# Two attentions: sigma by ScalarE's square root, the next layer norm inside the units, qkv in the drain, and queries of two heads per product

## What was changed

In the first attention ScalarE computes sigma by its square root in place of GpSimd's power, with a one-element square root and a one-element exponential issued ahead of them. ScalarE's and VectorE's parts of `heads0` are put in another order: exp(-nf) before the copies of kT, the rounding of the queries after four of these, the values last. The layer norm of the next sequence goes from the drain into the last units, its qkv products and bias sums into the drain. GpSimd's last gathers no longer stand ahead of sigma, and the embeddings of sequences 1 to 3 all come after the first `heads0`. In the second attention one product of 128 columns makes the queries of two heads, where the weights had each head's 64 columns twice; ScalarE and VectorE take the two halves of the result apart, so a sequence has 16 products for 20.

```diff
+    DRAIN_QKV = (7, 6, 0, 1)
+    KT_EARLY = 4
...
-        wq1 = wd_t[:, 0:1024]
+        wq1 = wd_t[:, 0:512]
+        QP = H // 2
+        NP1 = QP + H + TPB
...
                 m = a.mem
                 for s in range(UNITS):
+                    if early_ln is not None and s == UNITS - 7:
+                        rstd_step(early_ln, b + 1, TPB)
                     pool.wait_ge(a.rc, b * UNITS + s + 1)
                     if s >= 3:
                         pool.wait_ge(a.tr, b * UNITS + s - 2)
...
-            def powers0(b):
-                rstd_step(lnB, b, TPB)
-                if isinstance(b, int) and b == 0:
-                    gather(EARLY_GATHERS, 2 * NT)
-                pool.wait_ge(sig2, b + 1)
-                nc.gpsimd.tensor_tensor(st0[:, 2], st0[:, 1], phalf[:].rearrange("p (j h) -> p j h", j=TPB),
-                                        ALU.pow).then_inc(sigma, 1)
-
-            powers0(0)
+            rstd_step(lnB, 0, TPB)
+            gather(EARLY_GATHERS, 2 * NT)
             with pool.Fori(0, B - 1) as b:
-                normalise(a0, b)
-                powers0(b + 1)
+                normalise(a0, b, lnB)
             normalise(a0, B - 1)
             rstd_step(lnC, 0, TPB)
             nc.gpsimd.iota(iota_u[:], [[1, NU], [0, 2]], base=0, channel_multiplier=0,
...
+                    if s == UNITS - 2 and early_ln is not None:
+                        copy_xnT(early_ln, b + 1)
                     if tail is not None:
...
+            def copy_kT(b, n):
+                act.wait_ge(augT_ps, b * 2 * H + n + 1)
+                nc.scalar.copy(mB.kT[:, 0, n, :], bank[n % 4][:, :]).then_inc(augT_act, 1)
+
             def heads0(b):
 
                 act.wait_ge(qkv_sb, b * TPB + TPB)
                 nc.scalar.square(k2, k4).then_inc(squares, 1)
                 nc.scalar.copy(ka[:, :, :, 0:DH0], k4)
+                nc.scalar.activation(table_out[:, 0:1], ones[0:1, 0:1], ACT.Sqrt)
                 act.wait_ge(dev_rdy, b + 1)
                 nc.scalar.square(dev2, dev).then_inc(squares, 1)
                 nc.scalar.square(q2, q4).then_inc(squares, 1)
                 act.drain()
                 act.wait_ge(k_aug_rdy, b + 1)
+                nc.scalar.copy(k_st[:, half(0), :, 0, :].bitcast(F32R), k_aug[:, half(0)].unsqueeze(2).to_broadcast(both)).then_inc(st_hi, 1)
+                act.wait_ge(sig2, b + 1)
+                nc.scalar.activation(st0[:, 2], st0[:, 1], ACT.Sqrt).then_inc(sigma, 1)
+                nc.scalar.copy(k_st[:, half(1), :, 0, :].bitcast(F32R), k_aug[:, half(1)].unsqueeze(2).to_broadcast(both)).then_inc(st_hi, 1)
+                nc.scalar.activation(table_out[:, 1:2], ones[0:1, 0:1], ACT.Exp)
+                act.wait_ge(nf, b + 1)
+                nc.scalar.activation(st0[:, 6], st0[:, 5], ACT.Exp, scale=-1.0).then_inc(enf, 1)
+                for n in range(KT_EARLY):
+                    copy_kT(b, n)
+                act.wait_ge(aug, b + 1)
                 for q in range(2):
-                    nc.scalar.copy(k_st[:, half(q), :, 0, :].bitcast(F32R), k_aug[:, half(q)].unsqueeze(2).to_broadcast(both)).then_inc(st_hi, 1)
+                    nc.scalar.copy(q_st[:, half(q), 0:2, :].bitcast(F32R), q_aug[:, half(q)].unsqueeze(2).to_broadcast(both)).then_inc(st_hi, 1)
+                for n in range(KT_EARLY, H):
+                    copy_kT(b, n)
                 act.wait_ge(v_zero, 1)
                 for a in range(HPG):
                     last = nc.scalar.copy(mB.v[:, :, a:H:HPG, a * AUG:a * AUG + DH0],
                                           qkv0[:, :, 2 * D:].rearrange("p j (g a d) -> p j g a d", a=HPG, d=DH0)[:, :, :, a, :])
                 last.then_inc(v0_hi, 1)
-                for n in range(H):
-                    act.wait_ge(augT_ps, b * 2 * H + n + 1)
-                    nc.scalar.copy(mB.kT[:, 0, n, :], bank[n % 4][:, :]).then_inc(augT_act, 1)
-                    if n == 3:
-                        act.wait_ge(nf, b + 1)
-                        nc.scalar.activation(st0[:, 6], st0[:, 5], ACT.Exp, scale=-1.0).then_inc(enf, 1)
-                act.wait_ge(aug, b + 1)
-                for q in range(2):
-                    nc.scalar.copy(q_st[:, half(q), 0:2, :].bitcast(F32R), q_aug[:, half(q)].unsqueeze(2).to_broadcast(both)).then_inc(st_hi, 1)
                 for n in range(0, H, 2):
                     act.wait_ge(augT_ps, b * 2 * H + H + n + 1)
                     nc.scalar.copy(mB.qT[:, n, :], bank[n % 4][:, :]).then_inc(augT_act, 1)
 
+            act.wait_ge(consts, 1)
             copy_xnT(lnB, 0)
             for n in range(2):
                 act.wait_ge(kw_ps, n + 1)
...
-                attention(a0, b, lnB)
+                attention(a0, b, early_ln=lnB)
...
 
             def heads1(b):
 
-                for n in range(2 * H + TPB):
-                    act.wait_ge(p1_ps, b * (2 * H + TPB) + n + 1)
+                for n in range(NP1):
+                    act.wait_ge(p1_ps, b * NP1 + n + 1)
                     src = bank[n % 4][:, :]
-                    if n < H:
-                        nc.scalar.mul(mD.qT[:, n, :], src, a1.scale).then_inc(p1_hi, 1)
-                    elif n < 2 * H:
-                        nc.scalar.copy(mD.kT[:, 0, n - H, :], src).then_inc(p1_hi, 1)
+                    if n < QP:
+                        nc.scalar.mul(mD.qT[0:DH1, 2 * n, :], src[0:DH1, :], a1.scale)
+                        nc.scalar.mul(mD.qT[DH1:P, 2 * n + 1, :], src[DH1:P, :], a1.scale).then_inc(p1_hi, 1)
+                    elif n < QP + H:
+                        nc.scalar.copy(mD.kT[:, 0, n - QP, :], src).then_inc(p1_hi, 1)
                     else:
...
+                    if drained is not None:
+                        drained(s)
                     if 0 <= s - 4 < UNITS:
                         expT_lo(s - 4)
+                    if s == UNITS - 8 and early_ln is not None:
+                        ln_stats(early_ln, n * TPB, TPB)
+                    if s == UNITS - 5 and early_ln is not None:
+                        ln_scale(early_ln, n, n * TPB, TPB)
                     if s == UNITS and next_ln is not None:
...
                 dve.drain()
 
 
+            def add_bias(b, j, banks):
+                dve.wait_ge(qkv_ps, b * TPB + j + 1)
+                V.tensor_tensor(qkv0[:, j, :], bank[banks[j]][:, 0:3 * D], bqkv0[:], ALU.add).then_inc(qkv_sb, 1)
+
             def heads0(b, before=None):
 
 
                 def wide(s):
                     return st0[:, s].unsqueeze(3).to_broadcast([P, TPB, H, DH0])
 
-                for j in range(TPB):
-                    dve.wait_ge(qkv_ps, b * TPB + j + 1)
-                    src = bank[j if before is not None else FIRST_QKV[j]]
-                    V.tensor_tensor(qkv0[:, j, :], src[:, 0:3 * D], bqkv0[:], ALU.add).then_inc(qkv_sb, 1)
                 if before is None:
+                    for j in range(TPB):
+                        add_bias(b, j, FIRST_QKV)
                     keyb_low()
                 dve.drain()
                 V.tensor_reduce(st0[:, 0], q4, AX.X, ALU.add)
...
-                for q in range(2):
+                def k_low(q):
                     dve.wait_ge(st_hi, 4 * b + q + 1)
                     V.tensor_tensor(k_st[:, half(q), :, 1, :].bitcast(F32R), k_aug[:, half(q)].unsqueeze(2).to_broadcast(both),
                                     k_st[:, half(q), :, 0, :], ALU.subtract).then_inc(st_lo, 1)
+
+                k_low(0)
+                dve.wait_ge(sigma, b + 1)
+                V.tensor_scalar(st0[:, 4], st0[:, 2], EPS, None, ALU.add)
+                dve.drain()
+                V.reciprocal(st0[:, 4], st0[:, 4])
+                dve.drain()
+                V.tensor_tensor(st0[:, 5], st0[:, 3], st0[:, 4], ALU.mult).then_inc(nf, 1)
+                k_low(1)
+                dve.wait_ge(enf, b + 1)
+                V.tensor_scalar(st0[:, 7], st0[:, 6], 1.0, None, ALU.add)
+                dve.drain()
+                V.reciprocal(st0[:, 7], st0[:, 7])
+                dve.drain()
+                V.tensor_scalar(st0[:, 10], st0[:, 7], 2.0, DH0 ** -0.5, ALU.mult, ALU.add)
+                V.tensor_scalar(qa[:, :, :, DH0], st0[:, 7], -1.0, None, ALU.mult)
+                dve.drain()
+                V.tensor_tensor(qa[:, :, :, DH0 + 1], qa[:, :, :, DH0], st0[:, 8], ALU.mult)
+                V.tensor_tensor(qa[:, :, :, 0:DH0], q4, wide(10), ALU.mult)
+                dve.drain()
+                V.engine_nop().then_inc(aug, 1)
+                if before is not None:
+                    residual(a0, before)
+                for q in range(2):
+                    dve.wait_ge(st_hi, 4 * b + q + 3)
+                    V.tensor_tensor(q_st[:, half(q), 2:4, :].bitcast(F32R), q_aug[:, half(q)].unsqueeze(2).to_broadcast(both),
+                                    q_st[:, half(q), 0:2, :], ALU.subtract).then_inc(st_lo, 1)
                 dve.wait_ge(v0_hi, b + 1)
                 for a in range(HPG):
                     lo = a * AUG + DH0
```

(137 more changed lines are left out.)

## The computation

```python
# first attention (heads of 16)
Q, K, V = z @ Wq + bq, z @ Wk + bk, z @ Wv + bv        # split in 8 heads
qk = einsum('bhnd,bhmd->bhnm', Q, K)
mu_q = Q.mean(-1); var_q = ((Q - mu_q) ** 2).mean(-1)
sigma_q = sqrt(var_q + 1e-5)
nf_q = abs(Q - mu_q).sum(-1) / (sigma_q + 1e-5)
omega = (Q**2).sum(-1)[..., :, None] + (K**2).sum(-1)[..., None, :] - 2 * qk
omega = omega / (exp(-nf_q) + 1)
A = softmax(qk / sqrt(16) - omega)
h = h + (A @ V) @ Wo + bo
# second attention (heads of 64)
q, k, v = z @ w_q, z @ w_k, z @ w_v                     # split in 8 heads
h = h + (softmax(q / 8 @ k.T) @ v) @ w_out + b_out
```

## The kernel as it stood

| what | value |
|---|---|
| measured times (3 runs) | 1277.20, 1280.21, 1283.91 us; median 1280.21 |
| profiled execution | 1281.43 us, its span in the trace 1279.6 us |
| busy in the span | TensorE 1074.7, VectorE 1019.1, ScalarE 686.0, GpSimd 498.2 us |
| first attention, units (256 with the second): row maximum on VectorE | 690 ns each |
| GpSimd's power for sigma (L384), 128x32 | 4 times, 5440 ns each |
| GpSimd's power for a layer norm (L367), 128x4 | 16 times, 1101 ns each |
| a table load of ScalarE | 1283 ns; two in the whole program |
| layer norm on VectorE between two sequences | 0.86 + 0.38 + 0.17 us of statistics, 1.12 us of scaling |
| bias sums of qkv on VectorE (L798) | 2.4 us for a sequence |
| adding the gathered rows (L783, L785) | 0.68 + 0.69 us for a sequence |

### Its profile

One profiled execution on the slowest core, in us unless ns is written; L12 is line 12 of the kernel. 1 busy time (PEld: TensorE's weight loads), 2 busy tenths in 40 slices (PEclk: granted clock), 3 DMA queues, 4 the chain that ended last, 5 costly groups with the idle time before them and its releaser, 6 DMA issues.

```text
span 1279.6 us, 24104 instructions
## 1 busy us (share of the span) xinstructions
PE 1074.7 (84%) x7848; PEld 826.9 (65%) x7848; DVE 1019.1 (80%) x3131; ACT 686.0 (54%) x1461; POOL 498.2 (39%) x464
## 2 busy tenths in 40 slices
PE   5378787887877988988898886899899998989997
PEld 4355556565556777877787786465565656667765
DVE  5598796987989999999999982786775875844687
ACT  2376684866743444334433441685674875825333
POOL 6564471744714344334433522261450733610000
PEclk9599898998997999999999989999999999989999
DMA  4130000000000000000000002000000000000000
GB/s 109 27 132 1 1 0 0 0 0 0 1 1 1 2 2 2 2 2 2 1 2 2 1 2 114 11 2 1 0 0 0 0 0 1 1 1 1 1 8 25
DMA packets 6425, 14.63 MB, mean 11 GB/s; under 512 B 1855, under 2 KB 4482, under 8 KB 5762
## 3 DMA queue, kind: packets, MB, share of 16 engines
q1 hardware_dynamic: 5314, 11.42, 2.6%
q0 software_dynamic: 1024, 2.10, 0.6%
HBM read 12.47 MB, written 1.05 MB: 11 GB/s over the span
## 4 chain that ended last, share of the span: by engine, by line
PE 31%; issue 31%; DVE 27%; POOL 5%; ACT 3%; DVEq 1%; DMA 0%; SPq 0%; POOLq 0%; ACTq 0%
PE quad L1444 5%; PE bank L1439 4%; DVE a_eT L741 4%; PE quad L1159 4%; DVE w_v L976 4%; DVE i L893 4%; PE quad L1171 3%; PE quad L1342 3%; PE bank L1353 2%; DVE one_u L982 2%; PE bank L1286 2%; POOL a_en L375 1%; DVE bi L914 1%; PE bank L1322 1%; POOL wu L358 1%
## 5 line engine op out<-in xcount | busy, mean ns | idle before, releaser
L375 POOL TENSOR_TENSOR a_en<-a_e,a_rrec 128x512 f32<-128x512 f32 x256 | 265.3, 1041 | 288.4 <-DVE a_rrec L735 274.7
L467 ACT ACTIVATE a_e<-bank,a_negmax 128x512 f32<-128x512 f32 x256 | 176.3, 689 | 62.3 <-DVE a_negmax L728 51.9
L728 DVE TENSOR_REDUCE a_negmax<-bank 128x1 f32<-128x512 f32 x256 | 176.0, 690 | 41.0 <-PE bank L1379 25.3
L1159 PE MATMUL quad<-ident,a_en 128*128 128x128 f32 x1024 | 164.4, 284 | 45.6 <-DVE a_eT L741 38.3
L1159 PEld LDWEIGHTS quad<-ident,a_en 128*128 128x128 f32 x1024 | 110.2, 143 | 138.5 <-issue 121.8
L409 POOL TENSOR_TENSOR vals<-relu_in,g_sb 128x512 f32<-128x512 f32 x80 | 125.9, 1607 | 156.5 <-DVE one_u L982 120.2
L1171 PE MATMUL quad<-a_eT,a_v 128*128 128x512 f32 x512 | 174.4, 431 | 0.3 <-DVE a_eT L741 0.3
L741 DVE TENSOR_TENSOR a_eT<-quad,a_eT 128x512 fp32r<-128x512 f32 x256 | 172.2, 675 | 2.6 <-ACT a_eT L476 2.5
L1322 PE MATMUL bank<-xnT,wd 128*128 128x128 f32 x1024 | 137.4, 291 | 34.4 <-ACT relu_in L561 34.1
L476 ACT CAST a_eT<-quad 128x512 fp32r<-128x512 f32 x256 | 148.0, 578 | 17.5 <-PE quad L1159 17.5
L1322 PEld LDWEIGHTS bank<-xnT,wd 128*128 128x128 f32 x1024 | 127.1, 201 | 42.8 <-ACT relu_in L561 42.5
(11 more groups left out here) (213 smaller groups left out, 1891.4 us busy)
## 6 DMA issues: line engine op xcount, KB each, us to landing
wd<-in_pk_down SPq DMA_DIRECT2D x1, 2048.0 KB, 8.0
wu<-in_pk_up SPq DMA_DIRECT2D x1, 2048.0 KB, 12.6
wu<-in_moe_w SPq DMA_DIRECT2D x2, 1024.0 KB
out<-h SPq DMA_DIRECT2D x4, 256.0 KB, 2.3
wd<-in_num_rows SPq DMA_DIRECT2D x1, 512.0 KB
q_st<-in_pk_wqT SPq DMA_DIRECT2D x1, 512.0 KB
q_st<-in_pk_keys SPq DMA_DIRECT2D x1, 512.0 KB
wd<-in_a_wq SPq DMA_DIRECT2D x1, 512.0 KB
```

The lines of the kernel that those rows point to most:

```text
L375: nc.gpsimd.tensor_tensor(m.en[:, s % 3, :], m.e[:, s % 3, :], m.rrec[:, s % 4:s % 4 + 1].to_broadcast([P, S]), ALU.mult).then_inc(a.nr, 1)
L467: nc.scalar.activation(m.e[:, s % 3, :], bank[LOGITS[s % 3]][:, :], ACT.Exp, bias=m.negmax[:, s % 4:s % 4 + 1], accum_out=m.rowsum[:, s % ...
L728: V.tensor_reduce(m.negmax[:, s % 4:s % 4 + 1], bank[LOGITS[s % 3]][:, :], AX.X, ALU.max, negate=True).then_inc(a.mx, 1)
L1159: last = tp(bank[2 + s % 2][:, c * P:(c + 1) * P], m.en[:, s % 3, c * P:(c + 1) * P], ident[:])
```

## A guess before measuring

The prediction took a chain over all engines, not a full engine, to bound the first attention ahead of its first logits, and VectorE to limit the second's queries; 11 + 7 + 5.5 = 23.5 us saved gives 1256.5 us, between 1248 and 1266.

## Measured

The kernel now needs 1.6% less time.

The kernel takes 1259.74 us (median of 4 runs, 1256.7 to 1261.07) against 1280.39 us before: a ratio of 0.9835 with a 95% interval of 0.9803 to 0.9866, 20.7 us less. (Ratios and intervals further on are of the same kind, each to the kernel before.) The spans of the two traces differ by the same 20.7 us (1279.6 and 1258.9).

What follows compares the result with a forecast made beforehand.

Steps and rivals of the forecast that it cites:

- The first sequence: First attention, start to first row maximum: sigma no longer waits for GpSimd's power behind gathers; row maximum at about 56, -11 us.
- the overlap: First attention's three later boundaries: next layer norm in the last units, qkv and bias sums in the drain; gain 0.3 us each.
- The shorter chain of the heads: First attention, square of k to first logits at three later boundaries: exp(-nf) and queries' rounding go earlier; 2.1 us saved each.
- The root at later boundaries: First attention's later boundaries: exp(-nf) no longer waits for the 5.4 us power; counted within the 2.1 us each, not separately.
- The table loads: ScalarE, first attention's later boundaries: two loads of 1.28 us each fall into times when ScalarE would wait.
- The second attention: Query products: four fewer save 3.4 us, but VectorE becomes the limit; about 1.5 us for three sequences, 1 first, -5.5 together.

## Looking back

### Why the prediction was right, and where it was wrong

The main cause of the 20.7 us is the first square root, which brought 11.5 of them. Before, sigma of the first sequence was computed by GpSimd, whose in-order queue also issues the row gathers; VectorE sat idle for 11.9 us until it came. On ScalarE it takes 0.22 us, and neither sigma nor the gathers wait for the other. The first row maximum came at 55.45 us for 66.99; 56 was predicted. With the root alone put into the kernel before, the time fell by 12.7 us (ratio 0.9901, interval 0.9869 to 0.9934). Moving the power ahead of the gathers, embeddings last, gained nothing (1.0003): the gathers then stood behind 11.5 us of waiting and the 5.4 us power, and the last embedding began at 66.79. The logits were ready 13 us earlier there too (52.71 for 65.68), so it was the embeddings' place in VectorE's order that ate the gain; whether they could stand behind the first units was not tried.

- **The first sequence, -11 us predicted: right.** Sigma no longer waits behind GpSimd's gathers, and the three embeddings come behind the chain; -11.5 us measured.
- **"I give the overlap 0.3 us each": wrong, the step that failed.** Three sequences with the layer norm inside the units, and qkv with its sums in the drain, were to gain 0.9 us in all. The units (from a sequence's first row maximum to its last) grew from 42.6 to 45.0-45.7 us, 8.0 us in all, and only 1.8 us came back between the last row maximum and the square of k, with which the next heads begin. With the overlap undone and all else kept, the ratio to before was 0.9781 in place of 0.9835, about 6.9 us less, of which the stages show 4.7: the change contains a loss. (Units of the same code differ by up to 0.7 us between the traces, 42.5 to 43.2, so some 1.5 of the 8.0 us may not be the overlap's.) The prediction had the costs, 2.5 us of norm in the units and 2.4 us of sums in the drain, but gave no working for what was to outweigh them. The norm takes 3.0 us in the units, and VectorE, 92 to 94% busy in the units before, hides little of it. The drain, the steps of the pipeline behind the last unit's row maximum, ended 9.1 us behind it for 7.0: with the norm taken out and nothing put in it ended at 6.0, so the sums cost 3.1 us there, some 2.3 of their own, the rest in waits for their products (0.99 and 0.39 us at the first boundary); ahead of the first of these products TensorE idles 1.2 us until ScalarE has copied xnT. What the path got back behind the drain (3.2 us down to 0.5 between the last product with V and the square of k) was paid in the drain. With the norm left in the units and qkv put back, the three sequences together took the same as with both (230.4 and 230.3 us from the first row maximum of the first to that of the fourth): the qkv half is worth nothing, the norm half loses.
- **The shorter chain of the heads, 2.1 us each predicted: right in kind, mis-sized.** This is the way from the square of k to the first logits, with exp(-nf) and the queries' rounding ahead of the later key copies. It measured 3.0, 3.9 and 3.5 us, 10.4 in all for 6.3. Of it 7.9 us are the earlier start of the queries' transposes, the part argued for, and 2.5 us lie between that start and the first logits. What acts in the latter I had not seen: TensorE's clock. Before, TensorE idled 3.8 us ahead of the queries' transposes and ran them at a granted clock of 0.63 to 0.75 (a mean of its levels 1.2 and 2.4 GHz); after, it idles 0.1 to 2.3 us and runs them at 1.00. Filling only that gap of the kernel before with 20 transposes that compute nothing of use gave 1.00 as well, made this stretch 5.1 us for 7.8 at the second boundary, and the kernel 8.3 us faster (interval 5.5 to 11.3; the stages show 5.9). The change gets only part of that, 6.6 us for 7.8, because its transposes wait for copies of ScalarE that the new order puts later. The Trainium skill, page "TensorE: Matmul & The Clock Gate", section "Why this matters for your kernels", asks to keep idle gaps between bursts of matmuls short so that throughput does not drop; in this stretch the traces agree.
- **The root at later boundaries.** The prediction gave the shorter chain to the root and the new order together. With the root alone the three sequences' time from first row maximum to first row maximum fell by 1.2 us in all (234.4 to 233.2): VectorE took sigma up only 8.5 us behind the square of k, because other work stood ahead of it in its order (6.0 us with the new order), and the exponential of -nf then waited 0.9 us behind key copies on ScalarE. With both, the chain fell by 10.4. The new order with GpSimd's power kept was not run; before, sigma came from the power 9.6 us behind the square of k, and all that hangs on it came later still.
- **The table loads were to fall into times when ScalarE would wait: right in the main.** They take 1.28 us each; VectorE waits 0.27 us behind the first of a pair, and behind the second the exponential of -nf starts 0.45 us after its input is there (119.83 to 120.28), for 0.04 us before (132.60 to 132.64): some 0.7 us of the chain at a boundary, by these rows. The Trainium skill, page "ScalarE: Activation LUTs", section "What ACT_TABLE_LOAD costs", has the same 1283 ns, and about 1380 ns of drain on top, 2.66 us for a switch. The trace shows no such drain: a load from 114.14 to 115.42 is followed by the one-element root at 115.43.
- **The second attention, -5.5 us predicted for four fewer products a sequence: right in kind, somewhat small.** It measured 4.1 us between sequences (4.5 predicted) and 2.6 in the first heads (22.5 to 19.9 us, 1 predicted); why the first heads gain more than the others stays open. VectorE became the limit there, as said, with differences at 0.69 us each and TensorE waiting 0.30 us for them. With this part undone the ratio was 0.9875, 5.1 us more; the intervals overlap, but the stages went back to those of before (38.6 us between sequences, 22.7 in the first heads).

That the total came out within 3.3 us of the forecast is partly luck, because misses cancel: it was 7 us too favourable on the overlap, and a stretch whose code did not change took 1.5 us more, but it was 4 us too cautious on the chain and 1 us on the second attention.

### What to carry to other kernels

Work that is moved "under" a pipelined loop is free only on an engine with idle time there: look for the engine that sets the loop's pace, and if it is the one that gets the work, count most of its duration as a loss (here 2.4 of 3.0 us), and check whether the place that it leaves really gets shorter (here by 1.0 us). A short operation in the in-order queue of an engine that issues gathers belongs on another engine if one can do it; reordering that queue changes who waits, and here the gathers' embeddings, which stood ahead of the first row maximum, then waited. In a chain that hands work back and forth, look at TensorE's granted clock behind each of its waits, as a gap can cost time behind it too (here 1.8 to 2.7 us behind 3.8 us of idle time).

### What the runs showed that I had not expected

- Twenty transposes that compute nothing made the kernel before 8.3 us faster, 0.65% (interval 5.5 to 11.3 us), though TensorE is 84% busy in the whole span: only the stretch behind the wait counts.
- The layer norm's four scalings on VectorE take 1.12, 1.12 and 1.11 us in the drain, but 1.63, 1.58 and 1.57 us in the units, where GpSimd's product runs at the same time in part:

```profile
170.78 2.04 POOL L380 TENSOR_TENSOR a_en<-a_e,a_rrec 128x512 f32<-128x512 f32 x2
...
172.09 1.58 DVE L720 TENSOR_SCALAR xn<-h,mv,rstd 128x128 f32 x4
```

  The excess is all in the first of the four: it takes 0.86, 0.81 and 0.81 us, the other three 0.34 each as in the drain. In all three it starts while GpSimd's product runs and ends 0.08 to 0.09 us behind it (at the second boundary 172.90 for 172.81), so it looks as if it had waited for that product. The Trainium skill, "GPSIMD Engine Reference", section "1. Specifications", says that GpSimd shares its SBUF interfaces with VectorE and contends with some of its instructions; these rows agree, though no run here took GpSimd's product away from this place.
